# A graph-attention layer on one core: the stage that makes H, taken apart and put together anew

## The chip, the cores and the metric

One core of a Trainium2 chip. The time is that of one execution of the whole program in device microseconds; the median of three runs stands for a kernel.

## What is computed

`x` is 8192 x 256 in float32, `adj` 8192 x 8192 in int32 (0 or 1), `W` 256 x 256.

```python
h = maximum(layernorm(x), 0)
H = h @ W + b
s_src, s_dst = H @ w_att[:256], H @ w_att[256:]
scores = where(adj > 0, s_src[:, None] + s_dst[None, :] + b_att, -1e9)
x + softmax(scores, axis=1) @ H
```

In a row of the softmax `s_src` is a constant and falls out. So the kernel makes e = exp(s_dst - max) once for each of the 8192 nodes, and then, for each row of `adj`, the sums over its neighbours of e*H and of e; their quotient is the row's result.

## The kernel before, in words

Three stages follow one another. P is 128; x is cut into 64 tiles of 128 nodes, four tiles to a group, 16 groups.

**The H stage** makes G = relu(x - mean) W / std for every tile, with two more columns, the products with the halves of `w_att` (258 columns in all, `NE`). x comes through two buffers `x_in`, a group at a time in two halves (`load_x`, L251, on SP's queue); a buffer is loaded again when its group has been centred. At the same time GpSimd's queue loads `adj`: `load_tile` (L236) takes 128 rows in four DMAs that turn int32 into bf16; the first four row tiles are issued ahead of everything else on GpSimd, the identity matrix (L317, L319) included. VectorE takes mean and variance of each tile (bn_stats L595, bn_aggr L598), refines 1/std by a Newton step (L610 to L620), centres two tiles of a group (L602), while ScalarE centres the other two (L495). TensorE transposes each centred tile in two halves (`turn`, L382), ScalarE copies the result to SBUF (L500), TensorE multiplies with W (`times_w`, L391; a float32 matmul is two passes over its columns, and there are four of them to a tile with their weight loads), and ScalarE scales the product by 1/std into `g_ext` (L505). GpSimd adds up all groups for the mean of H (`add_group`, L328, 1024 elements at a time), which a row without neighbours needs. VectorE's `group` (L622) does in turn statistics of a group, `first_masks`, and the centring; `first_masks` (L695) is one step of the work on the first row tiles of `adj`: `make_mask` (L688, bf16 to 0 or 1 in fp8, four to a row tile) or `transpose_mask` (L693, four to a row tile).

**Between the stages** VectorE takes the extremes of s_dst in each partition (L720 to L723), GpSimd joins them over the partitions (`partition_all_reduce`, L334), ScalarE takes e (L546), VectorE scales it (L736). Then each tile of e*G is split into two float16 parts, so that TensorE can multiply fast and still be exact: ScalarE writes the high part (`high_part`, L556), the low part is the rest, on VectorE for three tiles of four (`low_part`, L750) and on GpSimd for the fourth in two steps (L343, L346). The two parts of a tile take the place of g_ext eight tiles back: 257 columns (the last is e itself) each, one part behind the other in 516 bytes each.

**The row stage** goes over the 64 row tiles of `adj`: 64 tiles x 2 parts are 128 matmuls of 257 float16 columns (`product`, L416) against the transposed mask, summed in one of four PSUM banks. The first three row tiles are multiplied together, piece by piece (`PIECES`, L64: 2, 2, 4, 4, ... tiles) as the parts get ready. VectorE makes the masks (L688) and transposes (L693) of a row tile four ahead, and the `epilogue` (L753 to L765) divides and adds the residual; SP loads x again for that and stores the result.

Each engine does its list in the order written; semaphores are the only order between engines.

Of the kernel before, what the change touches and what calls it, by code (L numbers as in the profile page):

```python
# [36 lines left out]
NE = D + 2  # L37

# [20 lines left out]
POOL_PART = 2  # L59
DVE_PARTS = [0, 1, 3]  # L60
# [8 lines left out]
EPI_STEPS = 5  # L69
# [9 lines left out]
def build(nc, x, adj, w_fc, b_fc, w_att, b_att, scratch, out):  # L79
    with ExitStack() as ctx:  # L80
# [3 lines left out]
        def sem(name):  # L84
# [3 lines left out]
        g_mem = sb("g_mem", [P, SHIFT + NT, NE])  # L88
# [4 lines left out]
        mean_var = sb("mean_var", [P, 2, GT, 2])  # L93
        neg_mean = sb("neg_mean", [P, 2, GT - DC])
# [4 lines left out]
        y_t = sb("y_t", [P, 2, NE])  # L99
# [14 lines left out]
        extremes_all = sb("extremes_all", [P, 3])  # L114
# [10 lines left out]
        lonely = sb("lonely", [P, 1])  # L125
        late = sb("late", [P, 3 * GT, D])
# [4 lines left out]
        parts = g_mem[:].rearrange("p t c -> p (t c)").bitcast(F16).rearrange("p (t h c) -> p t h c", h=2, c=NE)  # L131
# [4 lines left out]
        x_in = [g_mem[:, GT * k:GT * (k + 1)].rearrange("p t c -> p (t c)")[:, 0:GT * D].rearrange("p (n d) -> p n d", n=GT)  # L136
                for k in range(2)]
        scaled = y_t[:, :, 0:NV]
# [21 lines left out]
        g_acc = acc  # L160


        weights_in = sem("weights_in")

        x_in_s = [[sem(f"x_in_{k}_{who}") for who in ("dve", "act")] for k in range(2)]
# [26 lines left out]
        extremes_ready = sem("extremes_ready")  # L192
        extremes_all_ready = sem("extremes_all_ready")
# [6 lines left out]
        scaled_ready = sem("scaled_ready")  # L200
        lo_pool = sem("lo_pool")
# [48 lines left out]
        def _(sp):  # L250
            def load_x(w):  # L251
                for k in range(2):

                    wait(sp, y_dve, DC * (2 * w + k - 1))
                    sp.dma_start(x_in[k][:, 0:DC], x_groups[2 * w + k][:, 0:DC]).then_inc(x_in_s[k][0], 16)
                    wait(sp, y_act, (GT - DC) * (2 * w + k - 1))
                    sp.dma_start(x_in[k][:, DC:GT], x_groups[2 * w + k][:, DC:GT]).then_inc(x_in_s[k][1], 16)

            for w in range(2):
                load_x(w)  # L260
            with sp.Fori(2, NG // 2) as w:
                load_x(w)
# [51 lines left out]
        def _(pool):  # L314
            for i in range(RAW_TILES):
                load_tile(i, i)
# [4 lines left out]

            pool.wait_ge(g_ready, GT)
            nc.gpsimd.tensor_copy(g_part[:], g_ext[:, 0:GT, 0:D]).then_inc(part_sum, 1)

            def add_group(g):
                pool.wait_ge(g_ready, GT * (g + 1))
                pool.wait_ge(part_sum, g)
                nc.gpsimd.tensor_tensor(g_part[:], g_part[:], g_ext[:, bass.ds(g * GT, GT), 0:D], ALU.add).then_inc(part_sum, 1)  # L328

            with pool.Fori(1, NG - 1) as g:  # L330
                add_group(g)

            pool.wait_ge(extremes_ready, 3)
            nc.gpsimd.partition_all_reduce(extremes_all[:], extremes[:], P, bass.bass_isa.ReduceOp.max).then_inc(extremes_all_ready, 1)  # L334
            add_group(NG - 1)

            def low_parts(w):
                for half in range(2):
                    g = 2 * w + half
                    t = 4 * g + POOL_PART  # L340
                    pool.wait_ge(hi_ready, t + 1)
                    wait(pool, lo_pool, g - 1)
                    nc.gpsimd.tensor_tensor(scaled[:, half], g_ext[:, t, 0:NV], es[:, bass.ds(t, 1)].to_broadcast([P, NV]),  # L343
                                            ALU.mult).then_inc(scaled_ready, 1)
                    pool.wait_ge(scaled_ready, g + 1)
                    nc.gpsimd.tensor_tensor(parts[:, t, 1, 0:NV], scaled[:, half], parts[:, t, 0, 0:NV],  # L346
                                            ALU.subtract).then_inc(lo_pool, 1)

            low_parts(0)

            for i in range(RAW_TILES, AHEAD):
                pool.wait_ge(masked, F * (i - RAW_TILES + 1))
                load_tile(i, i % RAW_TILES)
# [5 lines left out]
            with pool.If(is_direct(pool) > 0):  # L359
                with pool.Fori(1, NT // UNROLL) as w:  # L360
                    low_parts(w)
                for i in range(AHEAD, 2 * RAW_TILES):
                    next_tile(i, i % RAW_TILES)
                with pool.Fori(2, NT // RAW_TILES) as w:
                    for n in range(RAW_TILES):
                        next_tile(RAW_TILES * w + n, n)

        @block.tensor
        def _(pe):
# [3 lines left out]
            def turn(w, m):  # L373
                t = 2 * GT * w + m
                g, n = 2 * w + m // GT, m % GT
                if n < DC:
                    pe.wait_ge(y_dve, DC * g + n + 1)
                else:
                    pe.wait_ge(y_act, (GT - DC) * g + n - DC + 1)
                wait(pe, yt_ready, t - 1)  # L380
                for k in range(KH):
                    mm = nc.tensor.transpose(turn_acc[:, m % 2, k * P:(k + 1) * P],  # L382
                                             y[:, m // GT % 2, m % GT, k * P:(k + 1) * P], ident[:])
                mm.then_inc(yt_psum, 1)

            def times_w(w, m):
                t = 2 * GT * w + m
                pe.wait_ge(yt_ready, t + 1)
                wait(pe, g_ready, t - GT + 1)
                for k in range(KH):  # L390
                    mm = nc.tensor.matmul(g_acc[:, m % GT, 0:NE], y_t[:, m % 2, k * P:(k + 1) * P], w_ext[:, k],  # L391
                                          start=(k == 0), stop=(k == KH - 1))
                mm.then_inc(g_psum, 1)

            def two_groups(w, last=False):
                for m in range(2 * GT):
                    if not (last and m == 2 * GT - 1):
                        turn(w, m + 1)
                    times_w(w, m)
# [14 lines left out]
            def product(bank, slot, t, part):  # L414

                return nc.tensor.matmul(acc[:, bank, 0:NV], at[:, slot, t // PACK, :, t % PACK], parts[:, t, part, 0:NV],  # L416
                                        start=(t == 0 and part == 0), stop=(t == NT - 1 and part == 1))

            def direct_products():

                for first, end in PIECES:
                    from_pool = sum(t % 4 == POOL_PART for t in range(end))
                    pe.wait_ge(lo_dve, end - from_pool)
                    wait(pe, lo_pool, from_pool)
                    for row in range(FIRST_ROWS):
                        if first == 0:
                            pe.wait_ge(transposed, F * (row + 1))
                        for t in range(first, end):
                            for part in range(2):
                                mm = product(row, row, t, part)  # L430
# [7 lines left out]
                def row_tile(i, bank, slot):  # L438
# [3 lines left out]
                    for t in range(NT):  # L442
                        for part in range(2):
                            mm = product(bank, slot, t, part)
# [34 lines left out]
        def _(act):  # L479
            act.dma_start(w_ext[:, :, 0:D], w_fc.rearrange("(k p) d -> p k d", p=P)).then_inc(weights_in, 16)  # L480
            act.dma_start(wa_b[:], w_att.partition_broadcast(P)).then_inc(weights_in, 16)
            act.dma_start(b_all[:], b_fc.partition_broadcast(P)).then_inc(weights_in, 16)
            act.dma_start(shift_terms[:, 0:1], b_att.partition_broadcast(P)).then_inc(weights_in, 16)
            act.wait_ge(consts, 2)

            def deviation(w, k):
                g = 2 * w + k
                act.wait_ge(var_ready, GT * (g + 1))
                nc.scalar.activation(std[:, bass.ds(GT * g, GT)], mean_var[:, k, :, 1], ACT.Sqrt, bias=eps[:, 0:1]).then_inc(std_ready, 1)

            def centre(w, k, n):
                g = 2 * w + k
                act.wait_ge(neg_mean_ready, g + 1)
                wait(act, yt_psum, GT * (g - 1))
                nc.scalar.activation(y[:, k, n], x_in[k][:, n], ACT.Relu, bias=neg_mean[:, k, n - DC:n - DC + 1]).then_inc(y_act, 1)  # L495

            def turned_y(t, slot):
                act.wait_ge(yt_psum, t + 1)
                wait(act, g_psum, t - 1)
                nc.scalar.activation(y_t[:, slot, 0:D], turn_acc[:, slot, 0:D], ACT.Copy).then_inc(yt_ready, 1)  # L500

            def scaled_g(g, n):
                act.wait_ge(g_psum, GT * g + n + 1)
                act.wait_ge(rstd_step, RSTD_STEPS * (g + 1))
                nc.scalar.activation(g_ext[:, GT * g + n], g_acc[:, n, 0:NE], ACT.Copy, scale=rstd[:, bass.ds(GT * g + n, 1)]).then_inc(g_ready, 1)  # L505

            def group(w, k, last=False):

                g = 2 * w + k
                for n in range(GT):  # L510
                    turned_y(GT * g + n, n % 2)
                    if not isinstance(g, int) or g > 0:
                        scaled_g(g - 1, n)
                    if n == 0 and not last:
                        deviation(w + k, 1 - k)
                    if 1 <= n <= GT - DC and not last:
                        centre(w + k, 1 - k, DC + n - 1)

            deviation(0, 0)
# [355 lines left out]
```

## Time and profile before

| | us |
|---|---|
| median of 3 runs | 1058.11 |
| lowest and highest | 1056.49 and 1058.12 |
| the profiled execution, its own time | 1057.54 |
| its span, from first to last instruction | 1055.6 |

1.9 us of the profiled execution lie around its span. Times in rows are from the span's start. PE is TensorE's matmul and transpose, PEld its weight load, DVE is VectorE, ACT ScalarE, POOL GpSimd, SP SyncE; an engine's name with a q is its sequencer, which issues DMAs. L416 is line 416 of the kernel. A matmul's duration in a row holds its way through the array, which overlaps the next matmul; the pace is read from starts, or from the chain.

### The profile page before, as it was taken

The page shows a single profiled execution, that of the slowest core. Times are in us where ns is not written, and L with a number is a line of the kernel's source. Part 1 is how long each engine was busy: PE and PEld are TensorE (multiplying, and loading weights), DVE is VectorE, ACT ScalarE, POOL GpSimd, SP SyncE. Part 2 cuts the span into 40 slices and gives each one's busy share as a digit, 9 for nine tenths or more (in the row PEclk, how much of TensorE's full clock was granted, in tenths as well). Part 3 has the DMA queues.
Part 4 walks back from the last instruction along what each step waited for, and adds up shares of the span by engine and source line. Part 5 has one row for each costly group of instructions (what it writes and reads, how often), then busy time and mean ns, then how long its engine had stood idle before and what let it go on. Part 6 is the DMA issues. An engine that isn't in the chain of part 4 may idle for free.

```text
span 1055.6 us, 22420 instructions
## 1 busy us (share of the span) xinstructions
PE 1003.8 (95%) x8582; PEld 867.4 (82%) x8582; DVE 735.1 (70%) x1235; ACT 92.8 (9%) x244; POOL 200.7 (19%) x311
## 2 busy tenths in 40 slices
PE   4788499999999999999999999999999999999997
PEld 3566278888888888888888888888888888888886
DVE  4689799997777666677666677666667766667511
ACT  3476461000000000000000000000000000000000
POOL 3234384212111111111111110111111111100000
PEclk9899699999999999999999999999999999999999
DMA  9942087999999888888888888888888988870000
GB/s 224 244 118 77 20 161 153 222 224 219 220 199 177 163 158 162 158 167 176 167 159 161 161 162 173 173 162 157 162 159 170 179 161 161 161 142 20 20 10 11
DMA packets 60631, 160.34 MB, mean 152 GB/s; under 512 B 6848, under 2 KB 23616, under 8 KB 60608
## 3 DMA queue, kind: packets, MB, share of 16 engines
q0 software_dynamic: 36864, 134.23, 66.4%
q1 hardware_dynamic: 23040, 25.18, 7.9%
q10 hardware_dynamic: 704, 0.66, 0.2%
q8 instruction: 11, 0.18, 0.1%
q14 instruction: 12, 0.10, 0.0%
HBM read 285.87 MB, written 8.39 MB: 279 GB/s over the span
## 4 chain that ended last, share of the span: by engine, by line
PE 88%; DMA 4%; DVE 4%; issue 2%; POOL 1%; ACT 0%; ACTq 0%; POOLq 0%; SPq 0%
PE acc L416 86%; DMA g_mem<-x 3%; DMA shift_terms<-L_gnn_b_att 1%; DVE stats L595 1%; PE acc L391 1%; DVE late L602 1%; DVE mask L688 0%; DVE newton L617 0%; POOL raw L236 0%; DVE mean_var L598 0%; PE turn_acc L382 0%; DVE turned L693 0%; DVE neg_mean L640 0%; DVE newton L613 0%; POOL g_part L328 0%
## 5 line engine op out<-in xcount | busy, mean ns | idle before, releaser
L416 PE MATMUL acc<-g_mem,turned 128*128 128x257 f16 x8192 | 920.9, 274 | 16.4 <-DVE g_mem L750 10.2
L416 PEld LDWEIGHTS acc<-g_mem,turned 128*128 128x128 fp8e4 x8192 | 801.4, 98 | 135.9 <-DVE g_mem L750 14.4
L688 DVE TENSOR_SCALAR mask<-raw 128x2048 fp8e4<-128x2048 bf16 x256 | 294.8, 1212 | 0.0
L236 POOL DMA_DIRECT2D raw<-adj x256 | 140.7, 551 | 643.9 <-DVE mask L688 629.5
L693 DVE STREAM_TRANSPOSE turned<-mask 128x512 int32<-128x512 int32 x256 | 245.7, 1015 | 0.1
L758 DVE TENSOR_SCALAR lonely<-acc 128x1 f32<-128x1 f32 x64 | 10.1, 157 | 270.7 <-PE acc L416 270.7
L391 PE MATMUL acc<-w_ext,y_t 128*128 128x258 f32 x256 | 74.5, 417 | 14.2 <-ACT g_mem L505 13.9
L391 PEld LDWEIGHTS acc<-w_ext,y_t 128*128 128x128 f32 x256 | 47.0, 204 | 22.7 <-ACT g_mem L505 11.8
L328 POOL TENSOR_TENSOR g_part<-g_part,g_mem 128x1024 f32<-128x1024 f32 x15 | 33.6, 2239 | 62.2 <-ACT g_mem L505 55.4
L382 PE MATMUL turn_acc<-ident,late 128*128 128x128 f32 x128 | 26.0, 287 | 15.7 <-POOL ident L319 11.2
L382 PEld LDWEIGHTS turn_acc<-ident,late 128*128 128x128 f32 x128 | 18.8, 149 | 23.7 <-POOL ident L319 11.2
L595 DVE BATCH_NORM_STATS2 stats<-g_mem 128x6 f32<-128x256 f32 x64 | 25.7, 405 | 17.4 <-DMA g_mem<-x 17.4
L750 DVE SCALAR_TENSOR_TENSOR g_mem<-g_mem,es (+1 forms) x48 | 32.2, 735 | 3.9 <-ACT g_mem L556 3.8
L765 DVE SCALAR_TENSOR_TENSOR late<-acc,rden,late 128x256 f32<-128x256 f32 x64 | 31.0, 484 | 5.5 <-DVE late L762 3.7
L505 ACT ACTIVATE g_mem<-acc,rstd 128x258 f32<-128x258 f32 (+1 forms) x64 | 29.9, 473 | 0.2 <-PE acc L391 0.2
L762 DVE SCALAR_TENSOR_TENSOR late<-late,lonely 128x256 f32<-128x256 f32 x64 | 29.8, 466 | 0.0
L556 ACT ACTIVATE g_mem<-g_mem,es (+1 forms) x64 | 27.2, 501 | 14.8 <-POOL g_mem L346 10.1
L756 DVE TENSOR_TENSOR late<-late,b_all 128x256 f32<-128x256 f32 x64 | 26.7, 418 | 0.0
L500 ACT ACTIVATE y_t<-turn_acc 128x256 f32<-128x256 f32 x64 | 24.3, 379 | 17.0 <-PE turn_acc L382 16.6
L495 ACT ACTIVATE late<-g_mem,neg_mean 128x256 f32<-128x256 f32 x32 | 16.2, 508 | 0.8 <-DVE neg_mean L640 0.8
L346 POOL TENSOR_TENSOR g_mem<-y_t,g_mem 128x257 f32 (+1 forms) x16 | 12.7, 794 | 3.1 <-POOL y_t L343 3.0
L759 DVE TENSOR_SCALAR den<-acc,inv_bound 128x1 f32<-128x1 f32 x64 | 13.3, 207 | 0.0
(54 smaller groups left out, 96.6 us busy)
## 6 DMA issues: line engine op xcount, KB each, us to landing
raw<-adj POOLq DMA_DIRECT2D x256, 512.0 KB, 9.2
g_mem<-x SPq DMA_DIRECT2D x32, 256.0 KB, 4.2
late<-x SPq DMA_DIRECT2D x64, 128.0 KB, 7.3
out<-late SPq DMA_DIRECT2D x64, 128.0 KB, 7.0
w_ext<-L_gnn_W_fc ACTq DMA_DIRECT2D x1, 256.0 KB, 3.9
wa_b<-L_gnn_w_att ACTq DMA_DIRECT2D x1, 256.0 KB, 5.7
b_all<-L_gnn_b_fc ACTq DMA_DIRECT2D x1, 128.0 KB, 9.7
shift_terms<-L_gnn_b_att ACTq DMA_DIRECT2D x1, 0.5 KB, 12.4
```

The costliest lines, as they stand in the source:

```text
L236: nc.gpsimd.dma_start(raw[q * QP:(q + 1) * QP, F * slot:F * (slot + 1)], adj_quarters[i, q]).then_inc(raw_in[slot], 16)
L328: nc.gpsimd.tensor_tensor(g_part[:], g_part[:], g_ext[:, bass.ds(g * GT, GT), 0:D], ALU.add).then_inc(part_sum, 1)
L382: mm = nc.tensor.transpose(turn_acc[:, m % 2, k * P:(k + 1) * P], y[:, m // GT % 2, m % GT, k * P:(k + 1) * P], ident[:])
L391: mm = nc.tensor.matmul(g_acc[:, m % GT, 0:NE], y_t[:, m % 2, k * P:(k + 1) * P], w_ext[:, k], start=(k == 0), stop=(k == KH - 1))
L416: return nc.tensor.matmul(acc[:, bank, 0:NV], at[:, slot, t // PACK, :, t % PACK], parts[:, t, part, 0:NV], start=(t == 0 and part == 0), ...
L505: nc.scalar.activation(g_ext[:, GT * g + n], g_acc[:, n, 0:NE], ACT.Copy, scale=rstd[:, bass.ds(GT * g + n, 1)]).then_inc(g_ready, 1)
L595: nc.vector.bn_stats(stats[:, n], x_in[k][:, n]).then_inc(stats_done, 1)
L688: nc.vector.tensor_scalar(mask[:, f], raw[:, F * slot + f], 0.0, None, ALU.is_gt, saturate=False).then_inc(masked, 1)
L693: nc.vector.transpose(turned[:, slot, :, f], words[:, f]).then_inc(transposed, 1)
L750: nc.vector.scalar_tensor_tensor(parts[:, t, 1, 0:NV], g_ext[:, t, 0:NV], es[:, bass.ds(t, 1)], parts[:, t, 0, 0:NV], ALU.mult, ALU.subtra ...
L762: nc.vector.scalar_tensor_tensor(base, g_mean, lonely[:, 0:1], shifted, ALU.mult, ALU.add).then_inc(epi_step, 1)
L765: nc.vector.scalar_tensor_tensor(y_out[:, n], acc[:, n, 0:D], rden[:, 0:1], base, ALU.mult, ALU.add).then_inc(out_ready, 1)
```

## The change

- All of x is loaded at once into `g_ext` itself, one DMA to a group (the first in two halves), first in SP's queue and with nothing to wait for. GpSimd makes the identity first, and issues the first four row tiles of `adj` after the last of x has landed. W's first use waits for two of ScalarE's four DMAs, not for all four.
- VectorE takes the statistics of a group well before its centring (`STATS_AFTER`), each group's kept in its own place. 17 mask steps stand in the H stage, from group 7 on (`EARLY_STEPS`), the other 7 of the first three row tiles after the first eight low parts (before: 14 in the loop over groups, the rest of the first two row tiles behind it, then the third).
- TensorE transposes two tiles at a time into one PSUM bank; ScalarE copies both with one instruction of 512 columns.
- GpSimd adds one tile (256 columns) at a time into the sum, loads row tiles 4 and 5 between the adds, and ends with three adds in place of VectorE's reduction.
- The maximum over the partitions is taken by a transpose on TensorE, a reduction and a scaling on VectorE, and a small matmul.
- All 64 low parts are VectorE's. The parts have 256 columns each; e's own high and low parts stand as two columns behind the high part of H. So a pair of matmuls has 256 and 258 columns (before 257 and 257). A tile takes 264 floats (1056 bytes), its high part begins at byte 528.
- The epilogue copies the two sums of e from PSUM, adds them, and goes on as before: two more small instructions.

```diff
+PITCH = 264
+HIGH = PITCH
+STATS_AFTER = {0: (1,), 1: (2,), 2: (3,), 3: (4, 5), 4: (6,), 5: (7, 8), 6: (9,), 7: (10,), 9: (11,), 11: (12,), 12: (13,), 13: (14,), 14: (15,)}
+EARLY_STEPS = [0] * 7 + [2, 3, 2, 3, 1, 1, 1, 1, 3]
...
-        g_mem = sb("g_mem", [P, SHIFT + NT, NE])
+        g_mem = sb("g_mem", [P, SHIFT + NT, PITCH])
...
+            sp.dma_start(g_ext[:, 0:DC, 0:D], x_groups[0][:, 0:DC]).then_inc(x_first_in, 16)
+            sp.dma_start(g_ext[:, DC:GT, 0:D], x_groups[0][:, DC:GT]).then_inc(x_in[0], 16)
+            for g in range(1, NG):
+                sp.dma_start(g_ext[:, GT * g:GT * (g + 1), 0:D], x_groups[g]).then_inc(x_in[g], 16)
...
+            pool.wait_ge(x_in[NG - 1], 16)
+            for i in range(RAW_TILES):
+                load_tile(i, i)
...
+                for n in range(GT):
+                    pool.wait_ge(g_ready, GT * g + n + 1)
+                    pool.wait_ge(part_sum, GT * (g - 1) + n + 1)
+                    nc.gpsimd.tensor_tensor(g_part[:, n], g_part[:, n], g_ext[:, GT * g + n, 0:D], ALU.add).then_inc(part_sum, 1)
...
+            with pool.Fori(1, 7) as g:
+                add_group(g)
+            pool.wait_ge(masked, F)
+            load_tile(RAW_TILES, 0)
+            with pool.Fori(7, 12) as g:
+                add_group(g)
+            pool.wait_ge(masked, 2 * F)
+            load_tile(RAW_TILES + 1, 1)
+            with pool.Fori(12, NG) as g:
+                add_group(g)
...
+            pe.wait_ge(extremes_ready, 3)
+            nc.tensor.transpose(side_acc[0:3, 0, 0:P], extremes[:], ident[:]).then_inc(extremes_turned, 1)
+            pe.wait_ge(max_step, 2)
+            nc.tensor.matmul(extremes_all, ones_n[0:3, :], max_diag[:], start=True, stop=True).then_inc(extremes_all_ready, 1)
...
+                def low_product():
+                    return nc.tensor.matmul(acc[:, bank, 0:D], turned_t, low[:, t], start=False, stop=False)
+                def high_product():
+                    return nc.tensor.matmul(acc[:, bank, 0:D + 2], turned_t, high_e[:, t], start=(t == 0), stop=(t == NT - 1))
...
+            for g in range(2, NG):
+                centre(g)
+                ahead = STATS_AFTER.get(g, ())
+                for k, later in enumerate(ahead):
+                    group_statistics(later, newton_of=g if k == 0 else None)
...
+                for j in range(EARLY_STEPS[g]):
+                    if not ahead:
+                        newton_step(g, j)
+                    first_masks(done + j)
...
+            nc.vector.tensor_scalar(e_high, e[:], TOP, None, ALU.mult).then_inc(es_ready, 1)
+            dve.wait_ge(es_ready, 2)
+            nc.vector.scalar_tensor_tensor(e_low, e[:], TOP, e_high, ALU.mult, ALU.subtract).then_inc(es_ready, 1)
...
             low_parts(0)
-            for f in range(1, F):
-                transpose_mask(2, 2, f)
+            for j in range(done, FIRST_ROWS * 2 * F):
+                first_masks(j)
```

## Rows read from the trace of the kernel before

**Rows 1.** The trace cut into stretches; columns are named in the first line.
```profile
core 0: us, PE busy (x) PEld busy (x) DVE busy (x) ACT busy (x) POOL busy (x), PEclk, DMA share, GB/s
...
57.77:112.99 55.22, 47.77 (x235) 37.93 (x233) 50.23 (x157) 38.78 (x110) 22.75 (x11) 0.97 0.23 69
112.99:138.40 25.41, 9.48 (x49) 6.19 (x50) 21.81 (x37) 9.12 (x21) 12.49 (x18) 0.60 0.29 59
...
168.10:1050.10 882.00, 881.98 (x7882) 769.58 (x7881) 603.22 (x864) 0.00 (x0) 122.71 (x227) 1.00 0.78 156
```
**Rows 2.** The chain that ended last: start, length, what.
```profile
2.36 12.45 DMA shift_terms<-L_gnn_b_att
...
33.40 10.82 DMA g_mem<-x
...
119.84 6.74 issue
126.58 2.16 POOL g_part L328
...
168.51 881.58 PE acc L416 x7880
```
**Rows 3.** Timeline, TensorE at 26.8 us, float32 matmuls: start, length.
```profile
26.81 1.02 PE L408 MATMUL side_acc<-turned,ones_n 128*128 128x256 f32 x4
27.67 0.38 PE L382 MATMUL turn_acc<-ident,late 128*128 128x128 f32 x2
27.89 1.04 PE L391 MATMUL acc<-w_ext,y_t 128*128 128x258 f32 x4
28.77 0.38 PE L382 MATMUL turn_acc<-ident,late 128*128 128x128 f32 x2
```
**Rows 4.** Timeline, the first 12 us.
```profile
1.43 8.68 POOL L236 DMA_DIRECT2D raw<-adj  x16 [0.86 <-POOLq L862]
...
6.57 0.71 DVE L602 TENSOR_SCALAR late<-g_mem,mean_var 128x256 f32<-128x256 f32 x2
...
11.17 0.69 PE L382 MATMUL turn_acc<-ident,late 128*128 128x128 f32 x2 [11.17 <-POOL ident L319]
```
**Rows 5.** DMA queues: packets, MB, share of 16 engines' span.
```profile
q0 software_dynamic: 36864, 134.23, 66.4%
q1 hardware_dynamic: 23040, 25.18, 7.9%
```
**Rows 6.** Timeline of one group late in the H stage: VectorE and GpSimd.
```profile
88.59 0.61 DVE L602 TENSOR_SCALAR late<-g_mem,mean_var 128x256 f32<-128x256 f32 x2
...
89.12 0.42 DVE L595 BATCH_NORM_STATS2 stats<-g_mem 128x6 f32<-128x256 f32 x1
...
91.29 1.23 DVE L688 TENSOR_SCALAR mask<-raw 128x2048 fp8e4<-128x2048 bf16 x1
...
91.45 3.10 POOL L328 TENSOR_TENSOR g_part<-g_part,g_mem 128x1024 f32<-128x1024 f32 x1 [3.94 <-ACT g_mem L505]
...
92.43 2.54 DVE L602 TENSOR_SCALAR late<-g_mem,mean_var 128x256 f32<-128x256 f32 x2
```
**Rows 7.** Timeline between the stages.
```profile
113.03 0.27 DVE L720 TENSOR_REDUCE extremes<-g_mem 128x1 f32<-128x64 f32 x1 [4.46 <-ACT g_mem L505]
...
119.80 0.15 DVE L729 TENSOR_SCALAR neg_m<-extremes_all 128x1 f32<-128x1 f32 x1 [0.39 <-POOL extremes_all L334]
...
122.69 1.88 PE L416 MATMUL acc<-g_mem,turned 128*128 128x257 f16 x8 [10.20 <-DVE g_mem L750]
122.73 1.29 DVE L750 SCALAR_TENSOR_TENSOR g_mem<-g_mem,es 128x257 f16<-128x257 f32 x3 [0.23 <-ACT g_mem L556]
...
124.74 2.87 DVE L693 STREAM_TRANSPOSE turned<-mask 128x512 int32<-128x512 int32 x3
```
**Rows 8.** Timeline: low parts while GpSimd works beside them, and the end.
```profile
148.56 8.08 DVE L750 SCALAR_TENSOR_TENSOR g_mem<-g_mem,es  x12
...
1050.11 0.16 DVE L758 TENSOR_SCALAR lonely<-acc 128x1 f32<-128x1 f32 x1 [12.61 <-PE acc L416]
```

More of the change, by code:

```diff
@@ L330, in _ @@
-            with pool.Fori(1, NG - 1) as g:
-                add_group(g)
[L333 to L347, printed above, removed]
@@ new lines, in _ @@
+            pool.wait_ge(masked, F)
[6 more added lines that the diff above has]
+                add_group(g)
+            for n, other in ((0, 1), (2, 3)):
+                pool.wait_ge(part_sum, NT)
+                nc.gpsimd.tensor_tensor(g_part[:, n], g_part[:, n], g_part[:, other], ALU.add).then_inc(part_sum, 1)
@@ L373, in turn @@
             def turn(w, m):
[L374 to L377, printed above, removed]
-                else:
[L379 to L383, printed above, removed]
+                q = 2 * PAIRS_G * w + m
@@ L384, in turn @@
                 mm.then_inc(yt_psum, 1)
             def times_w(w, m):
[L387 to L393, printed above, removed]
+                q = 2 * PAIRS_G * w + m
@@ L395, in two_groups @@
+                pe.wait_ge(yt_ready, q + 1)
+                for n in range(2):
+                    t = 2 * q + n
+                    wait(pe, g_ready, t - GT + 1)
+                    for h in range(KH):
+                        mm = nc.tensor.matmul(g_acc[:, (2 * m + n) % GT, 0:NE], y_t[:, m % 2, n * D + h * P:n * D + (h + 1) * P], w_ext[:, h],
+                                              start=(h == 0), stop=(h == KH - 1))
+                    mm.then_inc(g_psum, 1)
             def two_groups(w, last=False):
-                for m in range(2 * GT):
-                    if not (last and m == 2 * GT - 1):
+                for m in range(2 * PAIRS_G):
+                    if not (last and m == 2 * PAIRS_G - 1):
@@ L428, in direct_products @@
                         for t in range(first, end):
-                            for part in range(2):
-                                mm = product(row, row, t, part)
+                            mm = products(row, row, t)
                         if end == NT:
@@ L442, in row_tile @@
                     for t in range(NT):
-                        for part in range(2):
-                            mm = product(bank, slot, t, part)
+                        mm = products(bank, slot, t)
                     mm.then_inc(summed, 1)
@@ L531, in _ @@
             nc.scalar.activation(w_norm[:], w_norm_sq[:], ACT.Sqrt, scale=float(D * N)).then_inc(norm_root, 1)
-            with act.Fori(4, 6) as w:
-                for k in range(2):
-                    group(w, k)
-            with act.Fori(6, NG // 2 - 1) as w:
+            with act.Fori(4, NG // 2 - 1) as w:
                 for k in range(2):
@@ L749, in low_part @@
                 dve.wait_ge(hi_ready, t + 1)
[L750 removed]
+                nc.vector.scalar_tensor_tensor(low[:, t], g_ext[:, t, 0:D], es[:, bass.ds(t, 1)], high[:, t],
                                                ALU.mult, ALU.subtract).then_inc(lo_dve, 1)
```

270 lines of the change are left out of this document (134 added, 136 removed).

## Prediction

> **What bounds the kernel now.** Begin with the stretches [rows 1]. From 168 us to the end of the products TensorE is never idle at full clock: 84% of the span, in which only the pace of one matmul counts. From 58 to 113 us VectorE is busy 50.2 of 55.2 us, TensorE 47.8: the H stage, late, is VectorE's. From 113 to 138 us TensorE does 49 matmuls at a mean clock of 0.60 and no engine is full: a gap of waits. The chain [rows 2] says which: early in the H stage it runs through loads (the fourth of ScalarE's weight loads, landed at 14.8 us; a group of x that took 10.8), in the gap through GpSimd, with 6.7 us of issue and its late add behind the reduction over partitions; then 7880 matmuls in 881.58 us, 111.9 ns each. So three sums are needed: the end T of the H stage (now 113.0), the gap, and 8192 times a pace.
>
> **Pace of the row stage.** 257 columns at 2.4 GHz, the level that a granted clock of 1.00 is, take 107.1 ns; 4.8 ns are lost. Nearest rows without that loss: four float32 records of 256 columns, two passes each, start at 26.81 and end their turn at 27.67 [rows 3], 107.5 ns a pass against 106.7 of columns, 0.8 more; records of 258 columns take 0.88 us, 110.0 ns a pass, 2.5 more. The first reads rows of 1024 bytes from round addresses; of the second's, of 1032 bytes, every other one is off by 8; the float16 parts, 516 bytes apart, begin on a 16-byte boundary one time in four. The loss grows with the unevenness, and the change makes every start even. With 256 and 258 columns (mean 257, 107.1) the new pace lies between 107.9 and 109.6. I take 109.2, near the upper end, since here every pass has a weight load of its own, in float32 two share one. Worth (111.9-109.2) x 8184 = 22 us; the ends of the unknown are 0 and 33.
>
> The rule against it: the Trainium skill, "TensorE: Matmul & The Clock Gate", section "Back-to-back issue gap", gives N/2.4 + 2.5 ns with no term for the start address. By it 257 columns take 109.6 ns before and after, and nothing is won here; the trace's 111.9 does not agree with it.
>
> **When x and adj land.** Pieces of queue 1 took 7.9% x 16 x 1055.6 / 23040 = 58 ns of a DMA engine [rows 5]; x in rows of 1 KB is 8192 pieces and 272 semaphore writes, 8464 x 58 ns / 16 = 31 us. With the start and the weights among them I put the last group's landing at 34 us (26 to 40: the pieces before were of 1 and 2 KB). A group each 2 us is faster than any engine uses it, so the waits for x leave the chain. A row tile of adj is 576 pieces of 66.4% x 16 x 1055.6 / 36864 = 304 ns: 11 us. GpSimd issues 16 DMAs in 8.7 us [rows 4], now from 34 us on, so the first tile lands at 46, the others at 57, 68 and 79.
>
> **The H stage.** TensorE first waited for the identity until 11.2 us [rows 4], queued behind those 16 issues, then for the weights of 14.8 [rows 2]. Now the identity is first, group 0 is centred at 7.3 as before (6.57 and 0.71), the weights need two DMAs: the first product with W at some 9.5 (2 us for VectorE's work on the weights and the first copy, an estimate). From there 64 tiles at 1.10 us (27.67 to 28.77 [rows 3]; pairs change nothing in its work) are 70 us. ScalarE's wider copy saves it an instruction per pair and it is not full [rows 1]; nothing on the path. But VectorE's list decides. Until group 7 it runs ahead, then two masks of the first row tile stand ahead of the centring of group 8, queued behind a wait for the DMA: 46 + 2 x 1.14 (91.29 to 92.43 [rows 6]) = 48.4, while TensorE runs dry at about 45. From there to the centring of group 15: eight centrings x 0.53 (88.59 to 89.12), five groups of statistics x 2.17 (89.12 to 91.29), small steps 1.6 (an estimate), six masks x 1.14, six transposes x 0.96 (a third of 2.87 [rows 7]): 4.2 + 10.9 + 1.6 + 6.8 + 5.8 = 29.3, ending at 77.7. Two pairs and the last scaling follow, 5.4: T = 83 by VectorE's work alone, 86 by TensorE's (49 + 35.2 + 1.5).
>
> Now the stalls. Beside one add of 1024 elements two centrings took 2.54 us where they took 0.61 before [rows 6]: GpSimd holds VectorE up for as long as one add lasts. The new adds are a quarter as long, but start only after the DMA issues, at 43 us, seven groups behind, and 64 of them at 0.54 or more each (a quarter of 2.16 [rows 2]) last to 78 at least: GpSimd is beside VectorE nearly all the time. The row for that is the low parts: 12 in 8.08 us with GpSimd working, 0.67 each [rows 8], against 0.43 alone (1.29 for three [rows 7]), 0.24 more. Some eight instructions of a group are of such kinds (two centrings, the negated means, four Newton steps, a mask): 8 x 8 x 0.24 = 15 us at most, 0 at least. I take two thirds, since not every one meets an add: T = 83 + 10 = 93, between 86 and 98. Of the 113 before, 20 go.
>
> The Trainium skill, "SBUF — State Buffer", section "Who interferes with whom", has the second of the two wait until the first is done. By it, were each of the 64 to come at the start of an add, 64 x 0.54 = 35 us would be lost, T = 118; the row's 0.24 agrees with a wait, but with less than half of that.
>
> **The gap.** Before, the maximum was known 6.8 us after T (119.80 [rows 7]), and four masks of the third row tile lay in that wait free of cost. Now two small TensorE and two small VectorE steps take its place; I put 2.5 us from T (1.2 to 4; no row has them). From the maximum to the first product were 2.9 us; e's own high and low parts add some 0.5, so eight products run at T + 5.8. Then the third row tile stops TensorE: eight low parts, 0.67 each while GpSimd ends its adds, and seven mask steps, three masks and four transposes: 4.7 + 5.4 + 3.4 + 3.8 = T + 17.3. That wait is what is late next. Before, steady products began 25.4 us after T with 48 done. The clock has fallen by then (mean 0.60 in the gap [rows 1]): 2 us lost (0 to 5). Later the supply holds: 56 low parts x 0.43, four masks and four transposes, 33 us, lie beside 41 us of products for three row tiles; if they stayed at 0.67, 46 us, TensorE would lose some 5. GpSimd's share of the low parts costs nothing there. In the steady row stage VectorE is busy 603 of 882 us and the DMA share is 0.78 [rows 1], 0.80 at the new pace; two more tiny instructions per row tile (0.16 like L758 [rows 8]) vanish in VectorE's waits, but at the very end they show, 0.4 us with their semaphores.
>
> **The sum** on the profiled execution (1057.5; the median is 0.6 above it): T 93 + 17.3 + 2 + 8184 x 109.2 ns (893.7) + 0.4 for the mean of H (two records of 0.215 [rows 3]) + an end of 5.9 (5.5 before, from 1050.11 [rows 8]) + 1.9 around the span = 1014.
>
> **Rivals.** (a) GpSimd's short adds slip between VectorE's work: T = 86 by TensorE, low parts at 0.43, so 2 us less in the gap: 1005. For it: a block now ends after one short add. Against: GpSimd has a backlog. (b) The pace stays at 111.9, because the 4.8 ns are not of the address; then 22 us stay: 1036. For it: no row shows float16 matmuls from even addresses, and the skill's formula knows no address. Against: [rows 3]. (c) The load of x, now alone and first, is slow: adj waits for its last group, the masks for adj, the centring of group 8 for the masks. Its last landing L gives T = L + 59 (34 gives 93), so 1058 is reached at L = 78, where x moves at some 110 GB/s; at 90 us, 1070, slower. Against: the 58 ns a piece would have to be 130 or more. For: no row shows one queue moving more than a group by itself.
>
> **How the numbers follow.** Forecast 0.58, (a) 0.20, (b) 0.14, (c) with smaller slips of that kind 0.08, half of it slower. The low end is (a) with a pace of 108.5 (6 us less), 999; the high end takes in (b), 1036, which also holds T = 110 with the pace won. A change of 0.2%, 2.1 us, is about what measurement can tell: faster 0.94, same 0.02, slower 0.04.
>
> **What would show it.** In the changed profile: the row stage's chain at 109 ns a matmul; TensorE's first W product near 9.5 us; mask 0 waiting for a DMA until 46; the last scaling near 93; first products 6 us after it, a second start at 17, that wait named after transposed masks. A pace of 111.9, a T over 105 or under 84, or products held for low parts after the second start would make it wrong.

## The result and the profile after

The changed kernel takes **1024.79 us** (median of 4 runs, 1023.95 to 1025.55) against 1058.11 us in the runs beside it: a ratio of 0.9688, 95% interval 0.9671 to 0.9705. The profiled execution took 1025.39 us, its span 1023.6. The prediction was 1014, so the sign and the size were right and 11 us were missed, most of them in one term, the end of the H stage.

Where the 32.0 us between the two spans (1055.6 and 1023.6) came from: steady products start at 117.43 us instead of 138.40 [rows 1], 21.0 earlier, 10.6 of it because the H stage ends at 102.40 instead of 113.03 [rows 7] and 10.4 because the gap behind it is 15.0 us long instead of 25.4. The 8184 products left then cost 109.58 ns each (896.8 us), where 8144 at 111.87 (911.1) were left before: 14.3 less. Half clock, the end and the mean of H give back 3.3.

The stretches of the changed kernel, that answer to [rows 1], columns in the first line:

```profile
core 0: us, PE busy (x) PEld busy (x) DVE busy (x) ACT busy (x) POOL busy (x), PEclk, DMA share, GB/s
...
58.00:96.00 38.00, 30.29 (x142) 24.88 (x141) 37.83 (x89) 22.27 (x52) 30.21 (x42) 0.86 0.93 183
96.00:118.00 22.00, 8.95 (x44) 6.62 (x43) 18.58 (x40) 11.99 (x28) 10.39 (x15) 0.73 0.25 52
118.00:170.00 52.00, 52.00 (x452) 45.38 (x450) 45.03 (x85) 20.23 (x49) 4.33 (x8) 0.95 0.55 108
170.00:1000.00 830.00, 830.00 (x7576) 741.13 (x7575) 605.75 (x956) 0.00 (x0) 119.70 (x220) 1.00 0.80 159
```

In the last line 7576 matmuls fill 830.00 us, 109.6 ns each at full clock. In the first VectorE is busy 37.83 of 38.00 us, yet for only 89 instructions: one of them is far too long. The chain of waits of the changed kernel names the place (start, length, what), and then the gap and the half clock behind it:

```profile
63.04 0.10 DVE mask L697
63.14 8.14 issue
71.28 0.68 DVE newton L623
...
101.89 0.48 ACT g_mem L514
102.40 0.27 DVE extremes L739
...
110.27 3.41 DVE mask L697 x3
113.68 0.59 DVE turned L702
...
122.96 0.21 PE acc L424
123.17 0.12 PE acc L421
```

The timeline of VectorE and GpSimd at that place, the counterpart of [rows 6]:

```profile
56.33 4.91 POOL L333 TENSOR_TENSOR g_part<-g_part,g_mem 128x256 f32<-128x256 f32 x7
61.18 2.20 POOL L246 DMA_DIRECT2D raw<-adj  x4
63.39 8.54 POOL L333 TENSOR_TENSOR g_part<-g_part,g_mem 128x256 f32<-128x256 f32 x11
...
62.61 0.35 DVE L619 TENSOR_TENSOR newton<-rstd 128x4 f32<-128x4 f32 x1
62.96 8.40 DVE L697 TENSOR_SCALAR mask<-raw 128x2048 fp8e4<-128x2048 bf16 x1
71.28 0.68 DVE L623 SCALAR_TENSOR_TENSOR newton<-newton,var_eps 128x4 f32<-128x4 f32 x1
```

One mask, 1.2 us alone, lasts 8.40: it starts while GpSimd issues the load of row tile 4, and the adds behind that issue run past it. TensorE pays, as the list of its waits says (us in total, times, longest):

```profile
PE turn_acc L378 <- DVE late L652: 21.9, 6, 9.1
PE acc L424 <- DVE turned L702: 7.3, 1, 7.3
PE acc L424 <- DVE g_mem L772: 3.6, 1, 3.6
```

The start of the stage, with the page's row on the queue that loads x, against [rows 4, 5]:

```profile
11.68 1.93 PE L389 MATMUL acc<-w_ext,y_t 128*128 128x258 f32 x4
...
30.29 8.72 POOL L246 DMA_DIRECT2D raw<-adj  x16 [28.69 <-DMA g_mem<-x]
...
43.14 3.50 DVE L697 TENSOR_SCALAR mask<-raw 128x2048 fp8e4<-128x2048 bf16 x2 [0.68 <-DMA raw<-adj]
46.56 0.81 DVE L652 TENSOR_SCALAR late<-g_mem,mean_var 128x256 f32<-128x256 f32 x1
...
q1 hardware_dynamic: 26896, 25.18, 8.2%
```

And the stretch between the stages and the end, against [rows 7, 8]:

```profile
102.40 0.27 DVE L739 TENSOR_REDUCE extremes<-g_mem 128x1 f32<-128x64 f32 x1 [2.09 <-ACT g_mem L514]
104.65 0.16 DVE L749 TENSOR_SCALAR neg_m<-side_acc 128x1 f32<-128x1 f32 x1 [0.47 <-PE side_acc L415]
107.03 3.25 DVE L772 SCALAR_TENSOR_TENSOR g_mem<-g_mem,es 128x256 f16<-128x256 f32 x8
108.26 0.37 PE L424 MATMUL acc<-g_mem,turned 128*128 128x258 f16 x1 [3.64 <-DVE g_mem L772]
110.19 3.49 DVE L697 TENSOR_SCALAR mask<-raw 128x2048 fp8e4<-128x2048 bf16 x3
113.60 3.77 DVE L702 STREAM_TRANSPOSE turned<-mask 128x512 int32<-128x512 int32 x4
117.43 0.39 PE L424 MATMUL acc<-g_mem,turned 128*128 128x258 f16 x1 [7.30 <-DVE turned L702]
...
1017.64 0.16 DVE L780 COPY e_sums<-acc 128x2 f32<-128x2 f32 x1 [11.88 <-PE acc L424]
```

### The profile page after: what moved, and what is told of

The parts are those of the page before. It is cut to its first block, busy times and chain, and to the rows that moved or that the text cites. A ratio compares the mean times of both kernels' runs of the same rounds, so it can differ in the third digit from the quotient of the medians.

```text
span 1023.6 us, 22601 instructions
## 1 busy us (share of the span) xinstructions
PE 982.0 (96%) x8585; PEld 870.3 (85%) x8585; DVE 758.6 (74%) x1380; ACT 91.0 (9%) x213; POOL 192.6 (19%) x326
## 4 chain that ended last, share of the span: by engine, by line
PE 89%; DVE 5%; SPq 2%; DMA 2%; issue 2%; ACT 0%; POOL 0%; ACTq 0%; DVEq 0%
PE acc L424 44%; PE acc L421 44%; SPq L264 2%; DMA raw<-adj 1%; DVE late L652 1%; DMA g_mem<-x 1%; DVE mask L697 1%; DVE turned L702 1%; DVE stats L606 1%; PE acc L389 1%; DVE newton L619 0%; ACT g_mem L567 0%; DVE rstd L626 0%; DVE newton L623 0%; POOL raw L246 0%
## 5 line engine op out<-in xcount | busy, mean ns | idle before, releaser
L424 PE MATMUL acc<-g_mem,turned 128*128 128x258 f16 x4096 | 897.6, 274 | 10.9 <-DVE turned L702 7.3
L421 PE MATMUL acc<-g_mem,turned 128*128 128x256 f16 x4096 | 897.2, 273 | 0.0
L697 DVE TENSOR_SCALAR mask<-raw 128x2048 fp8e4<-128x2048 bf16 x256 | 303.8, 1249 | 7.5 <-ACT late L580 6.8
L780 DVE COPY e_sums<-acc 128x2 f32<-128x2 f32 x64 | 10.1, 158 | 230.0 <-PE acc L424 229.8
L389 PE MATMUL acc<-w_ext,y_t 128*128 128x258 f32 x256 | 65.8, 403 | 0.0
L333 POOL TENSOR_TENSOR g_part<-g_part,g_mem 128x256 f32<-128x256 f32 x60 | 49.5, 851 | 10.2 <-ACT g_mem L514 9.1
L514 ACT ACTIVATE g_mem<-acc,rstd 128x258 f32 (+1 forms) x64 | 29.6, 476 | 23.0 <-DVE rstd L626 11.0
L772 DVE SCALAR_TENSOR_TENSOR g_mem<-g_mem,es (+1 forms) x64 | 25.7, 477 | 0.0
L509 ACT ACTIVATE y_t<-turn_acc 128x512 f32<-128x512 f32 x32 | 18.9, 590 | 5.3 <-PE turn_acc L378 5.3
L652 DVE TENSOR_SCALAR late<-g_mem,mean_var 128x256 f32<-128x256 f32 x32 | 15.9, 537 | 0.0
```

Of the source, the lines that this page charges most:

```text
L333: nc.gpsimd.tensor_tensor(g_part[:, n], g_part[:, n], g_ext[:, GT * g + n, 0:D], ALU.add).then_inc(part_sum, 1)
L389: mm = nc.tensor.matmul(g_acc[:, (2 * m + n) % GT, 0:NE], y_t[:, m % 2, n * D + h * P:n * D + (h + 1) * P], w_ext[:, h], start=(h == 0), s ...
L421: return nc.tensor.matmul(acc[:, bank, 0:D], turned_t, low[:, t], start=False, stop=False)
L424: return nc.tensor.matmul(acc[:, bank, 0:D + 2], turned_t, high_e[:, t], start=(t == 0), stop=(t == NT - 1))
L514: nc.scalar.activation(g_ext[:, GT * g + n, 0:NE], g_acc[:, n, 0:NE], ACT.Copy, scale=rstd[:, bass.ds(GT * g + n, 1)]).then_inc(g_ready, 1)
L697: nc.vector.tensor_scalar(mask[:, f], raw[:, F * slot + f], 0.0, None, ALU.is_gt, saturate=False).then_inc(masked, 1)
```

## The experiments

Two questions: what keeps the H stage until 102, and whether the pace is the address's. Times are single ones except in the first and the last row; the kernel before took 1057.4 to 1058.3 beside them. The four times of the changed kernel lie 1.6 us apart, so a difference of some 2 us in a single time says little without its trace. T is the start of VectorE's extremes, "steady" the second start of TensorE's products.

| run | us | T | steady | longest held VectorE instructions, H stage |
|---|---|---|---|---|
| changed kernel | 1024.79 | 102.4 | 117.4 | mask, 8.40 |
| adds left out | 1005.2 | 84.9 | 99.5 | none |
| adds early | 1020.29 | 98.5 | 113.5 | 6.84 and 5.83 |
| long adds | 1027.76 | 105.2 | 122.3 | 3.36 |
| one break | 1018.56 | 97.7 | 112.7 | 2.32 |
| paced adds | 1022.1 | 103.2 | 118.9 | 5.65 and 4.18 |
| paced, adj early | 1018.71 | 100.0 | 115.5 | 4.19 |
| row tiles 0, 1 first | 1022.15 | 102.4 | 117.5 | 8.37 |
| all that helped | 1013.92 | 95.4 | 110.6 | 1.75 |

**Adds left out.** The loops over add_group go; the copy counts for all tiles at once, and the sum of H is that of the first four tiles alone.

```diff
-nc.gpsimd.tensor_copy(g_part[:], ...).then_inc(part_sum, GT)
+nc.gpsimd.tensor_copy(g_part[:], ...).then_inc(part_sum, NT)
-with pool.Fori(1, 7) as g: add_group(g)
...
```

> Leaves out GpSimd's 60 adds of the sum over H (the sum is of the first four tiles alone); the loads of adj and everything else stay. Theory (the unbroken run of adds keeps VectorE from its operands): the mask that took 8.40 us takes about 1.2, the centring of group 15 comes at 78 to 81 instead of 95.5, the last scaling at 85 to 88 instead of 102.4, and the low parts at 0.41 to 0.43; about 1009 to 1011 us by the device's time, 14 to 16 less. Rival 1 (VectorE's own list is that long, or the loads of adj hold it): the last scaling stays near 100 and the time at 1022 or more. Rival 2 (the half clock of TensorE in this stage sets its end): it stays above 93.

1005.2 us, T = 84.87, every mask of the stage at 1.2:

```profile
62.28 1.23 DVE L691 TENSOR_SCALAR mask<-raw 128x2048 fp8e4<-128x2048 bf16 x1
...
84.87 0.27 DVE L733 TENSOR_REDUCE extremes<-g_mem 128x1 f32<-128x64 f32 x1 [5.44 <-ACT g_mem L508]
```

So 17.5 of the 102.4 us are GpSimd's adds, and neither VectorE's own list, nor the loads, nor the half clock sets the end: both rivals fall. The time fell by 19.6, 4 more than expected.

**Adds early.** Groups 1 to 3 ahead of the wait for x.

```diff
+with pool.Fori(1, 4) as g: add_group(g)
 pool.wait_ge(x_in[NG - 1], 16)
 for i in range(RAW_TILES): load_tile(i, i)
-with pool.Fori(1, 7) as g: add_group(g)
+with pool.Fori(4, 7) as g: add_group(g)
```

> GpSimd adds groups 1 to 3 before it waits for the last group of x, so that the backlog at the end of its 16 DMA issues is 4 groups instead of 7. Backlog theory: the long hold of the mask (8.40 us) shrinks to under 4, the last scaling comes at 93 to 98 instead of 102.4, the time at 1016 to 1021. Rival (adds cost VectorE the same wherever they stand, as many collisions as there are adds): the last scaling stays within 2 us of 102 and the time within 2 of 1025.

1020.29, inside the expected range, T = 98.5 just outside of it; but the reason was not as put: the hold did not shrink to under 4, there were two, 6.84 at 40.62 us (GpSimd's 16 issues had just ended) and 5.83 at 56.42 (the load of row tile 4). A smaller backlog is not what ends them.

**Long adds.** One add of 1024 elements a group instead of four of 256.

```diff
-for n in range(GT):
-    pool.wait_ge(g_ready, GT * g + n + 1)
-    pool.wait_ge(part_sum, GT * (g - 1) + n + 1)
-    nc.gpsimd.tensor_tensor(g_part[:, n], g_part[:, n], g_ext[:, GT * g + n, 0:D], ALU.add)...
+pool.wait_ge(g_ready, GT * g + GT)
+pool.wait_ge(part_sum, GT * g)
+nc.gpsimd.tensor_tensor(g_part[:], g_part[:], g_ext[:, bass.ds(GT * g, GT), 0:D], ALU.add)...
```

> The new kernel with GpSimd's adds of four tiles at once, 15 of 1024 elements (2.17 us each by the kernel before) instead of 60 of 256. Theory A (VectorE is held until an unbroken run of adds breaks, whatever their length): the same work of some 33 to 43 us is run off, holds of up to 8 us as before, the last scaling at 98 to 106. Theory B (each collision costs the rest of one add): fewer but four times longer collisions, five or so a group of up to 2.2 us, no single hold over 2.5 us, and an end near that of the short adds too, 98 to 106; the longest wait of a VectorE instruction tells the two apart.

T = 105.2, and no instruction over 3.36 (a mask of 1.2 and one wait of 2.1): collisions with single long adds, as theory B has it. But theory A does not fall by this. A short add waits for the add four ahead of it, a long one for the add just ahead (`part_sum`), so here no run of adds is unbroken. Behind the load of row tile 4:

```profile
62.09 2.37 POOL L332 TENSOR_TENSOR g_part<-g_part,g_mem 128x1024 f32<-128x1024 f32 x1
64.71 2.34 POOL L332 TENSOR_TENSOR g_part<-g_part,g_mem 128x1024 f32<-128x1024 f32 x1 [0.25 <-POOL g_part L332]
...
61.81 2.68 DVE L618 TENSOR_TENSOR newton<-rstd 128x4 f32<-128x4 f32 x1
```

GpSimd pauses 0.25 us between the two, and the Newton step that asked during the issue ends with the first of them: both theories allow that. The short adds gain 2.8 us of T over these, with the one long hold counted.

**One break.** After the load of row tile 4, GpSimd waits for one more mask.

```diff
 load_tile(RAW_TILES, 0)
+pool.wait_ge(masked, F + 1)
 with pool.Fori(7, 12) as g: add_group(g)
```

> After it has issued the load of row tile 4, GpSimd waits for one more mask of VectorE's before it goes on with its adds; nothing else is changed. The mask that took 8.40 us was the one that waited when these adds began. Theory A (what asks while GpSimd issues DMAs stays locked out until the following run of adds breaks; one that asks during an add waits for that add only): that mask takes 1.2 us, the last scaling comes at 94 to 97, the time is 1016 to 1020. Theory B (the backlog locks out some instruction wherever the adds stand): another instruction is held for 5 us or more and the last scaling stays within 3 of 102.

1018.56, in theory A's range; T = 97.7 is 0.7 past its 97, and no instruction is held for 5 us, as theory B wanted. The timeline of this run, GpSimd and VectorE at the same place as above:

```profile
61.44 2.87 POOL L246 DMA_DIRECT2D raw<-adj  x4
64.64 15.76 POOL L333 TENSOR_TENSOR g_part<-g_part,g_mem 128x256 f32<-128x256 f32 x18 [0.34 <-ACT g_mem L515]
...
62.96 1.22 DVE L698 TENSOR_SCALAR mask<-raw 128x2048 fp8e4<-128x2048 bf16 x1
64.17 1.22 DVE L698 TENSOR_SCALAR mask<-raw 128x2048 fp8e4<-128x2048 bf16 x1
65.30 0.73 DVE L627 SCALAR_TENSOR_TENSOR rstd<-newton,rstd 128x4 f32<-128x4 f32 x1
```

The same mask at the same time takes 1.22 us, and beside a run of 18 adds VectorE's next instruction waits for one of them at most (0.73). One wait gives 4.7 us of T back and 6.2 us of time.

**Paced adds.** Each group only when VectorE has centred the group two later; with row tiles 0 and 1 first (below).

```diff
...
 with pool.Fori(7, 12) as g:
+    pool.wait_ge(y_dve, DC * (g + 3))
     add_group(g)
...
```

> GpSimd adds each group only when VectorE has centred the group two later (so a run of adds starts just after a VectorE instruction and has at most four to six adds), and TensorE takes row tiles 0 and 1 first. By the theory that unbroken runs of adds lock VectorE out: no VectorE instruction is held over 3 us, the last scaling at 90 to 96, 1011 to 1016. Rival (the sum of short collisions, 60 adds, is what is left, wherever they stand): the last scaling stays at 97 to 99 as with one break, 1015 to 1017.

A miss: 1022.1, T = 103.2. At both DMA issues the waits behind them were met already, so nothing stood between issue and adds, and the holds came back at just these places:

```profile
61.42 2.18 POOL L246 DMA_DIRECT2D raw<-adj  x4
63.61 7.54 POOL L333 TENSOR_TENSOR g_part<-g_part,g_mem 128x256 f32<-128x256 f32 x8
...
84.49 2.21 POOL L246 DMA_DIRECT2D raw<-adj  x4
86.71 4.14 POOL L333 TENSOR_TENSOR g_part<-g_part,g_mem 128x256 f32<-128x256 f32 x6
...
63.19 5.65 DVE L700 TENSOR_SCALAR mask<-raw 128x2048 fp8e4<-128x2048 bf16 x1
...
86.69 4.18 DVE L622 TENSOR_TENSOR newton<-rstd 128x4 f32<-128x4 f32 x1
```

**Paced, adj early.** The paced run, with one wait changed.

```diff
-pool.wait_ge(x_in[NG - 1], 16)
+pool.wait_ge(x_in[9], 16)
```

> The last one with the loads of adj let go when group 9 of x is in, not the last one. If the wait for adj (the first mask at 43 us, TensorE dry from 44) is the next step of the chain: first mask at 33 to 38, the last scaling 2 to 5 us ahead of the last run's, 1007 to 1013. Rival (x and adj share the DMA engines and the late groups of x come later, or VectorE was ahead enough): within 1 us of the last run, or slower.

1018.71, but not by the expected way: the first mask came at 45.1 us instead of 43.0, not at 33 to 38. That speaks for the rival, that x and adj share the DMA engines; letting adj go earlier gained nothing here. The 3.4 us go with a hold behind the load of row tile 4 that was 2.36 instead of 5.65.

**Row tiles 0 and 1 first.**

```diff
-for first, end in PIECES:
+for first, end, rows in [(0, 2, (0, 1)), (2, 4, (0, 1)), (4, 8, (0, 1)), (0, 8, (2,))] + ...:
-    for row in range(FIRST_ROWS):
+    for row in rows:
```

> TensorE multiplies row tiles 0 and 1 with all eight first tiles before it turns to row tile 2, whose masks are still being made; then row tile 2 with the eight, then as before. Theory (in the gap after the H stage it only waits for the masks of row tile 2): 24 of the products that follow the wait at 117.4 us are done ahead of it, the time falls by 24 x 0.11 = 2.6 us at full clock, up to 5 at half clock: 1020 to 1022.5. Rival (low parts, not masks, are late there): no change, within 1 us of 1025.

1022.15, 2.6 less, the theory's number for full clock, though of a single time. The trace says it plainer: steady products still start at 117.5, with 32 done instead of 8. So it is the masks of row tile 2 that are late there.

**The pace: high part at byte 524.**

```diff
-HIGH = PITCH
+HIGH = PITCH - 2
```

> The high part of each tile begins at byte 524 of its slot instead of 528 (12 instead of 0 beyond a multiple of 16); the low part stays at 0. Address theory: each high product costs 3 to 4 ns more, the mean goes from 109.6 to 111.2 to 111.7 ns, and the time up by 12 to 17 us, to 1037 to 1042. Rival (the pace follows from the number of columns alone): 109.6 and 1025 unchanged.

1024.59, 109.6 ns: nothing moved, and the address theory as I had put it (each uneven start costs) is out.

**The kernel before with aligned slots**, and then **with 258 columns at the old places.**

```diff
-g_mem = sb("g_mem", [P, SHIFT + NT, NE])
+g_mem = sb("g_mem", [P, SHIFT + NT, 264])
...
```

> The kernel before with its slots 1056 bytes apart instead of 1032, so that both parts of every tile start on a multiple of 16 bytes; still 257 columns each. Address theory: 109.2 to 109.6 ns a product instead of 111.9, the time 18.5 to 22 us less, 1036 to 1040. Rival, which the unmoved pace of the run with the high part at byte 524 speaks for (an odd number of columns is what costs): 111.9 ns and 1058 unchanged. If it needs both, an odd count and an uneven start, this run shows 109.6 as by the address theory and the next one tells.

```diff
-acc[:, bank, 0:NV], ..., parts[:, t, part, 0:NV]
+acc[:, bank, 0:NE], ..., parts[:, t, part, 0:NE]
...
```

> The kernel before with its slots where they were (parts 516 bytes apart, three of four starts off a multiple of 16), but parts and products of 258 columns instead of 257; the last column holds a number that nothing uses. Address theory: one more column costs 0.4 ns, the three uneven starts remain, 112.3 ns a product and 1061 to 1062. Odd count theory (alone, or together with the uneven start): 110.0 ns, 15 us less, 1042 to 1044, although a column was added.

The first: 1043.62, 14.2 less, where the address theory wanted 18.5 to 22. The second: 1056.66, where it wanted 1061 to 1062, and the odd count theory 1042 to 1044. So each misses every range that was put. Their chains have the same 7880 products as [rows 2]; first the aligned one:

```profile
169.96 866.81 PE acc L416 x7880
```

and the one with 258 columns:

```profile
168.26 881.58 PE acc L416 x7880
```

110.0 and 111.9 ns: two parts of 257 columns instead of 256 and 258 cost 0.4 over the changed kernel's 109.6, the places of the parts 1.9. So the places do matter, but by the run at byte 524 not the start alone.

**Uneven slots.**

```diff
-PITCH = 264
-HIGH = PITCH
+PITCH = 261
+HIGH = 262
```

> The new kernel with its slots 1044 bytes apart instead of 1056 and the high part at byte 524: the low parts of four tiles in a row start at 0, 4, 8 and 12 beyond a multiple of 16, the high parts at 12, 0, 4 and 8. Theory A (each start off a multiple of 16 costs about 3 ns, as three of four did in the kernel before; the one at byte 524 is an exception that needs another reason): mean 111.5 to 112, 1040 to 1046. Theory B (what costs is that a part starts within the 16 bytes in which the part ahead of it ends, as in the kernel before three times of four and in the run at byte 524 never; here once in two tiles): mean 110.0 to 110.5, 1028 to 1033. Theory C (12 costs nothing, 4 and 8 do): half of the products cost 3 ns, mean 111, 1035 to 1038.

1026.66, a little under the range of theory B since T was 100.6 here. The pace is read from 200 to 1000 us of this run:

```profile
200.00:1000.00 800.00, 800.00 (x7268) 709.23 (x7266) 574.27 (x903) 0.00 (x0) 112.63 (x207) 1.00 0.78 156
```

800 us / 7268 = 110.1 ns, theory B. The single products say it plainer. Time from one product's start to the next, mean over the last 40 row tiles of each trace, in the order of the parts:

```
before, parts 516 bytes apart:   109.2 113.0 112.5 112.8
changed kernel, low and high:    109.2 110.0
high part at byte 524:           109.2 110.0
uneven slots, low high, 4 tiles: 108.4 109.6  109.2 110.0  113.3 109.2  112.0 109.2
```

In the uneven slots the lows start at 0, 4, 8, 12 and the highs at 12, 0, 4, 8 beyond a multiple of 16, and only two of the eight are slow: the lows of the third and fourth tile, the only ones that start in the same 16 bytes in which the part read just before ends. In the kernel before that held for three parts of four, and three of four are slow. That it is 16 bytes follows from the same row: counted in 8, the low of the third tile would share none (it starts at byte 8, the part before ends at byte 4), yet it is slow; counted in 32, half of the second tiles' lows would share them (start at 20, end before at 16), and those take 109.2 like the rest.

**All that helped.** Adds of groups 1 and 2 while GpSimd waits for x; after its 16 issues a break until VectorE has ended the statistics of group 10; the loads of row tiles 4 and 5 behind the last add; row tiles 0 and 1 first.

```diff
+with pool.Fori(1, 3) as g: add_group(g)
 pool.wait_ge(x_in[NG - 1], 16)
 for i in range(RAW_TILES): load_tile(i, i)
+pool.wait_ge(neg_mean_ready, 11)
-with pool.Fori(1, 7) as g: add_group(g)
-pool.wait_ge(masked, F)
-load_tile(RAW_TILES, 0)
...
+with pool.Fori(3, NG) as g: add_group(g)
...
 nc.gpsimd.tensor_tensor(g_sum, ...).then_inc(g_sum_ready, 1)
+pool.wait_ge(masked, F)
+load_tile(RAW_TILES, 0)
+pool.wait_ge(masked, 2 * F)
+load_tile(RAW_TILES + 1, 1)
```

> All that helped, put together: GpSimd adds groups 1 and 2 while it waits for x, lets VectorE end the statistics of group 10 after its 16 DMA issues before it adds on, and issues the loads of row tiles 4 and 5 only after its last add, so that no run of adds follows a DMA issue while VectorE asks; TensorE takes row tiles 0 and 1 first. Theory (an instruction of VectorE that asks during a DMA issue of GpSimd is locked out until the adds behind it break): no VectorE instruction in the H stage is held over 2 us, the last scaling at 92 to 96, 1009 to 1014, which beats both kernels. Rival (some other instruction is locked out in the long run of adds): one of 4 us or more, the last scaling at 97 or later, 1015 or more. A third way: the late loads of row tiles 4 and 5 starve the row stage, seen as waits of TensorE for masks after 140 us.

**1013.92 us** (median of 5 runs, 1013.32 to 1014.46), ratio to the kernel before 0.9589, interval 0.9575 to 0.9602: below that of the change, which it beats by some 1%. Its timeline:

```profile
42.15 22.08 POOL L329 TENSOR_TENSOR g_part<-g_part,g_mem 128x256 f32<-128x256 f32 x26 [2.61 <-ACT g_mem L512]
...
63.55 1.75 DVE L695 TENSOR_SCALAR mask<-raw 128x2048 fp8e4<-128x2048 bf16 x1
...
95.41 0.27 DVE L737 TENSOR_REDUCE extremes<-g_mem 128x1 f32<-128x64 f32 x1 [2.08 <-ACT g_mem L512]
...
99.30 7.56 POOL L246 DMA_DIRECT2D raw<-adj  x8
```

In an unbroken run of 26 adds no instruction of VectorE is held for more than one (1.75 for a mask), and TensorE waits for no mask after 110.6 us: the late loads cost nothing.

## Why the prediction was right, and where it was off

**The end of the H stage** (93 predicted, 102.4 measured, 9.4 of the 11 us). The part without stalls came out: 83 by VectorE, 86 by TensorE, and 84.9 with the adds left out. In part that is luck, since its steps err in small ways that mostly cancel: x landed by 30 us instead of 34 and row tile 0 near 43 instead of 46, the first product with W came at 11.7 instead of 9.5, the two masks took 3.50 instead of 2.3, and group 8 was centred from 46.6 on instead of 48.4. What failed is the step "I take two thirds ... T = 83 + 10": a term for single collisions, of one short add each. Adds cost 17.5. There are 60 of them beside a copy, not 64, and in the run behind the issue they took 0.69 each (ten in 6.85 us), not 0.54. Single collisions were sized about right in total: 10.5 remain in the best version (95.4 less 84.9), which has no other, though it also starts its adds elsewhere. The hold behind the DMA issue was not in the sum at all; the break took 4.7 off T. TensorE's granted clock also fell for a while (a mean of 0.86 from 58 to 96 us, 1.00 in the run with the break). Rival (a), that short adds slip in, fell.

The Trainium skill, "SBUF — State Buffer", section "Who interferes with whom", says that of GpSimd and a VectorE instruction that uses the port pair the two share, the one who issues first has it for its whole instruction and the other waits. The trace agrees in the runs of adds that follow no DMA issue (a mask beside them takes 1.7 to 1.8 us instead of 1.2), and not for the 8.40, which is ten adds long.

**The gap** (17.3 predicted, 15.0 measured). The maximum came 2.25 us after T (2.5), the low parts cost 0.41 each (3.25 for eight) instead of 0.67, since GpSimd's last add had ended at 106.30, before the first of them: 2.1 of the 2.3 us. The wait that was named as next to be late was, 7.3 us for the masks of row tile 2.

**The pace** (109.2 predicted, 109.58 measured, 3.1 us over 8184 products). The direction and most of the size were right, rival (b) fell, but the reason was only half right: "the loss grows with the unevenness" is not what the runs show. It is the neighbour that counts. The 110.0 ns of 258 float32 columns [rows 3], which the prediction put down to uneven rows, is what 258 float16 columns take at an even start too. By the formula of the Trainium skill, "TensorE: Matmul & The Clock Gate", section "Back-to-back issue gap", given there for an isolated matmul and called too high for many columns in a stream of weight loads and matmuls, 256, 257 and 258 columns take 109.2, 109.6 and 110.0 ns. The trace agrees to the decimal for 256 and 258 where no part shares its 16 bytes (109.2 and 110.0 above); it is 0.4 above it for 257 (110.0 with aligned slots), and 2.3 for the kernel before. I had put its 109.6 as the upper end and went below it; it was the value.

**Clock and end.** The half clock behind the second start lasted until 123.2 (0.21 us a product in the chain, 0.11 after it). From 117.43 to 1017.64 are 900.2 us for products worth 896.8: 3.4 lost, where 2 and 0.4 for the mean of H were put. The end took 6.0 us (5.9).

Sum of the misses: 9.4 - 2.3 + 3.1 + 1.0 = 11.2, from 1014.2 to 1025.4, the profiled execution. Rival (c) did not come: x was faster than assumed.

## What to carry to other kernels

Where two engines share a resource, price not only one collision but what stands in the other's queue: a run of short instructions right behind a DMA issue held its neighbour ten times as long as one of them, and one wait put between the two gave 6 us back. Lay tables of matmul operands out so that no operand begins in the 16 bytes in which the one read before it ends. Test a layout theory with a case in which its rival gives another number: the run with aligned slots alone would have been taken as proof of "start on 16 bytes"; only uneven starts without such a neighbour told the two apart.

## What the runs showed that was not expected

In the nine traces with short adds, 16 runs of adds began within 0.02 us of the end of a DMA issue; in 11 of them the VectorE instruction that asked just before or within half a microsecond of the first add (a mask, a negated mean, a Newton step) lasted 2.3 to 8.4 us. Apart from what was queued behind a held one, no VectorE instruction lasted over 2 us anywhere else up to 110 us, and none where a wait, or GpSimd's copy, stood between issue and adds. A hold ended with the run of adds in some cases (6 adds in 4.14 us, held 4.18) and inside the run in others (held 8.40, the eleventh add 1.69 long). Why the adds behind an issue don't let VectorE in, and what ends it, stays open; it wasn't tried with another instruction of GpSimd in the adds' place, and whether it is the pause or the time since the issue that frees VectorE wasn't told apart.

A part that starts in the 16 bytes in which the previous one ends takes 112.0 to 113.3 ns instead of 109.2 to 110.0. The products beside it gain a little (108.4 to 109.6), so that each such part costs 2.1 ns net in the uneven slots (a mean of 110.10 instead of 109.58, two parts of eight) and 2.5 in the kernel before (111.87 instead of the 110.0 of aligned slots, three of four). Starts at 4, 8 or 12 without such a neighbour cost nothing; 257 columns cost as much as 258 (110.0).
